# Edge gather in 16 chunks of 128 columns with two buffers, in place of 32 chunks of 64 with three

### What is the reference?

```python
M = Bc * Nc                                   # 16384 nodes
h = (x_flat @ W_gat).reshape(M, HEADS, NUM_EXPERTS)
...
e = leaky_relu(a_src[src] + a_dst[dst], 0.2)   # 262144 edges and one loop per node
e_max = segment_max(e, dst, num_segments=M)
ee = jnp.exp(e - e_max[dst])
denom = segment_sum(ee, dst, num_segments=M)
alpha = ee / (denom[dst] + 1e-16)
agg = segment_sum(h[src] * alpha[:, :, None], dst, num_segments=M) ...
...                                           # scores of agg choose two of four experts per node
for ei in range(NUM_EXPERTS):
    hh = jax.nn.gelu(x @ W1[ei] + b1[ei], approximate=False)
    out = out + g[..., None] * (hh @ W2[ei] + b2[ei])
```

### What does the change do?

A chunk becomes 128 columns wide and the ring gets two buffers in place of three, so it holds 256 columns instead of 192. A chunk now takes a whole group of the feed-forward layer: ScalarE does all four activation steps of the group, for both lanes, ahead of the chunk's exponential; VectorE adds both halves of the biases after the chunk; SyncE stores both halves and loads the next group's input after each chunk. TensorE's program and the number of gathers stay.

```diff
--- before.py
+++ after.py
@@ -25,7 +25,7 @@
 Y_STEPS=dict(pe=["h0","h1","y0","h2","y1","h3","y2","y3"], act=[f"g{e}" for e in range(4)], dve=["b0","b1"])
 NE=262144; EC=NE//P
 RC=EC
-CW=64; NCH=RC//CW; NB=3
+CW=128; NCH=RC//CW; NB=2
 OOB=float(1<<20)
 BIG=1e30
 ROW=24
@@ -299,8 +299,8 @@
             for j in range(NCH):
                 sp.wait_ge(s_sum,j+1)
                 sp.dma_start(sums3[:,j*CW:(j+1)*CW,:],rch[:,j%NB,:,:]).then_inc(s_sst[j%NB],16)
-                y_store(j//2,j%2)
-                if j%2 and j+1<NCH: y_load((j+1)//2)
+                for q in range(2): y_store(j,q)
+                if j+1<NCH: y_load(j+1)
             for q in range(2):
                 for l in range(2): sp.wait_ge(s_yst[q][l],16*GI)
             yv=yd.rearrange("(n p) f -> p n f",p=P)
@@ -840,9 +840,9 @@
             ended(act,GL,G_STEPS,GI)
 
             for j in range(NCH):
-                for u in range(2*(j%2),2*(j%2)+2):
+                for u in range(4):
                     for B in YL:
-                        need(act,B,Y_STEPS,j//2,f"pe:h{u}")
+                        need(act,B,Y_STEPS,j,f"pe:h{u}")
                         A.activation(B.hT[:,u%2,:],B.ps[u%2][:,:],ACT.Gelu,bias=lb1[:,u:u+1]).then_inc(B.act,1)
                 act.wait_ge(s_xa,j+1)
                 A.activation(xe,xe,ACT.Exp).then_inc(s_xd,1)
@@ -1254,7 +1254,7 @@
                 lk(last)
                 V.tensor_copy(carry[:,b,:],R[:,CW-1,:]).then_inc(s_sum,1)
                 dve.wait_ge(s_sum,j+1)
-                bias1(j//2,j%2)
+                for q in range(2): bias1(j,q)
 
             cr=carry[:,(NCH-1)%2,:]
             V.tensor_copy(rowx[:,0,:],cr[:,0:20])
```

### What does the profiler show before the change?

The page is one execution under the profiler, slowest core; times in us unless marked ns, Lnnn a source line. Parts: engine busy times, 40 slices in busy tenths (PEclk is TensorE's granted clock), DMA queues, the critical chain, the costliest instruction groups (busy, mean ns, idle before and its releaser), DMA issues.

```text
span 6177.3 us, 72150 instructions
## 1 busy us (share of the span) xinstructions
PE 2620.6 (42%) x28363; PEld 1928.6 (31%) x28363; DVE 2330.9 (38%) x4995; ACT 1257.0 (20%) x2749; POOL 2692.2 (44%) x2593
## 2 busy tenths in 40 slices
PE   5666766766789688864310110210221101102300
PEld 5666656655422266754210100100111001101200
DVE  7754555556734577681011110101221100101336
ACT  2332333332333344441100000000110000000100
POOL 0000000000154500005677777777577777776763
PEclk9888888888688799985555555555555555555555
DMA  0021122221366404001111111111111111111123
GB/s 29 5 35 30 24 35 35 33 35 26 64 147 160 119 1 28 0 0 26 47 28 24 21 24 19 21 24 22 26 37 26 22 21 21 26 19 19 46 51 106
DMA packets 317185, 229.32 MB, mean 37 GB/s; under 512 B 178046, under 2 KB 264879, under 8 KB 314607
## 3 DMA queue, kind: packets, MB, share of 16 engines
q1 hardware_dynamic: 213582, 179.40, 13.6%
q0 software_dynamic: 82016, 33.49, 5.2%
q10 hardware_dynamic: 21344, 13.11, 0.8%
HBM read 153.09 MB, written 72.71 MB: 37 GB/s over the span
## 4 chain that ended last, share of the span: by engine, by line
PE 30%; issue 25%; another core or an unknown queue 21%; DVE 17%; ACT 5%; DMA 1%; POOL 1%; ACTq 0%; SPq 0%; DVEq 0%; POOLq 0%
PE bank L387 29%; DVE arena L1253 2%; DVE arena L1190 1%; POOL arena L375 1%; DVE arena L1195 1%; DMA arena<-gate_rows 1%; DVE arena L1343 1%; ACT arena L846 1%; DVE arena L946 1%; DVE arena L947 1%; DVE arena L1055 0%; DVE ln_stat L1054 0%; DVE arena L1193 0%; DVE arena L1061 0%
## 5 line engine op out<-in xcount | busy, mean ns | idle before, releaser
L387 PE MATMUL bank<-arena 64*64 64x64 f32 (+12 forms) x26246 | 2333.9, 287 | 3014.2 <-issue 1091.1
L387 PEld LDWEIGHTS bank<-arena 64*64 64x64 f32 (+5 forms) x26246 | 1663.8, 163 | 3670.3 <-issue 1710.3
L375 POOL DMA_INDIRECT arena<-node_table,arena x2048 | 2147.6, 1049 | 727.1 <-issue 644.5
L352 POOL MEMSET arena<- 128x512 f32 x1 | 0.5, 529 | 1521.4 <-DVE h_res L1039 1521.4
L1227 DVE TENSOR_TENSOR arena<-bank,arena 128x512 f32<-128x512 f32 x64 | 43.3, 690 | 1434.5 <-remote 1168.6
L846 ACT ACTIVATE arena<-bank,arena 128x512 f32<-128x512 f32 x128 | 87.0, 687 | 2271.2 <-remote 967.8
L367 POOL DMA_INDIRECT edge_dst_terms<-arena,start_idx x128 | 125.8, 983 | 722.8 <-DVE arena L1215 683.0
L387 PE MATMUL bank<-ident,arena 128*128 128x128 f32 (+2 forms) x2048 | 294.5, 316 | 178.6 <-ACT arena L817 81.1
L387 PEld LDWEIGHTS bank<-ident,arena 128*128 128x128 f32 (+2 forms) x2048 | 262.5, 189 | 213.1 <-DVE arena L1196 107.4
L1129 DVE TENSOR_TENSOR arena<-arena 128x512 f32<-128x512 f32 x256 | 170.2, 691 | 180.1 <-PE bank L387 99.9
L356 POOL DMA_INDIRECT arena<-row_pivots,pivot_row_idx x128 | 132.7, 1036 | 224.0 <-DVE pivot_row_idx L1101 109.4
(11 more groups left out here) (352 smaller groups left out, 2624.5 us busy)
## 6 DMA issues: line engine op xcount, KB each, us to landing
arena<-gate_rows SPq DMA_DIRECT2D x256, 256.0 KB
arena<-node_table,arena POOLq DMA_INDIRECT x2048
sums_sorted<-arena SPq DMA_DIRECT2D x32, 768.0 KB
expert_out<-arena SPq DMA_DIRECT2D x64, 256.0 KB
arena<-expert_out SPq DMA_DIRECT2D x16, 1024.0 KB
sort_exchange<-arena SPq DMA_DIRECT2D x14, 1024.0 KB, 3.9
arena<-in_x_dram ACTq DMA_DIRECT2D x34, 256.0 KB, 3.4
edge_dst_terms<-arena SPq DMA_DIRECT2D x1, 4096.0 KB, 21.6
```

Source lines behind the costliest of these rows:

```text
L375: G.indirect_dma_start(out=rch[:,j%NB,c,:],out_offset=None,in_=tbl, in_offset=bass.IndirectOffsetOnAxis(ap=gidx[:,j*CW+c:j*CW+c+1],axis=0) ...
L387: mm=lambda o,a,b,st=True,sp_=True: nc.tensor.matmul(o,a,b,start=st,stop=sp_,skip_group_check=True)
```

### What were the times without the change?

| what | value |
|---|---|
| measured median of 3 | 6188.28 us |
| profiled execution, its time | 6178.98 us |
| profiled execution, its span | 6177.3 us |
| TensorE matmul busy | 2620.6 us (42%) |
| VectorE busy | 2330.9 us (38%) |
| GpSimd busy | 2692.2 us (44%) |
| ScalarE busy | 1257.0 us (20%) |
| gathers of line 375 | first at 3018.5 us, last at 5891.9 us |

### Faster or slower?

Run time went up by 0.78%.

| | before | after |
|---|---|---|
| median | 6187.09 us (4 runs) | 6240.22 us (4 runs, 6232.51 to 6243.5) |
| profiled execution, its span | 6177.3 us | 6230.8 us |

The ratio after to before is 1.0078, with a 95% interval of 1.0058 to 1.0098: slower, and the medians are 53 us apart. The gathers by line answer to the earlier trace rows; the view of GpSimd's waits over the same stretch follows (engine and line, releaser: us in total, times, longest).

The account below looks back on a forecast made before the run. From about 3018 us the kernel was taken as bound by GpSimd's gathers. 6188 + 12 (waits) + 12 (tail) + 5 (unfinished group) = 6217 us; predicted 6215 us, range 6150 to 6290.

Parts of the forecast that it names:

- the floor: GpSimd's 2048 gathers, busy plus issue: all stay after the change, so 2792 us stays.
- the layer lags behind them: Second feed-forward layer behind the gathers: a group takes 224 us against 179 for 128 gathers, lagging about 45 us.
- the equal slack of both rings: Buffer ring: two chunks of 64 ahead before, one chunk of 128 after, both near 179 us.
- the waits in the loop: GpSimd's waits for the store that frees a buffer: about 95 us in place of 82.6, so +12 us.
- The reason given: For the waits: each chunk's exponential stands behind all four activation steps, and one late chunk holds back 128 gathers.
- the tail: Last chunk after the gathers: longer scans, wider operations and a store of twice 768 KB, about +12 us.
- an unfinished group: End of the loop: the last feed-forward group may still be unfinished, some 5 us.
- fewer VectorE instructions: VectorE in the gather stage: halving its instructions gains nothing, since it idles most of this stage.
- The forecast rival: Halved VectorE instructions speed a third of the gathers (-100 us), waits shrink, about 6100 us; faster by over 0.3%: 0.22.
- The sum: Whole kernel: 6188 + 12 + 12 + 5 = 6217 us.

Follow-up runs that it names:

- the thinned layer: Three of four 128-token tiles of each second-weight product left out of the woven layer, in both kernels: before 6150.39 us, after 6158.83 us.

### Why was the prediction right in direction and too small?

The main cause of the loss: the second feed-forward layer, whose 16 groups are woven into GpSimd's 2048 gathers, runs slower than they do, 224 us a group against about 179 us for 128 gathers, so it lags; after the change this lag makes GpSimd wait 31.7 us more inside the loop (114.3 against 82.6) and 44.8 us more behind it (63.6 against 18.8). With three quarters of the layer's second products left out, so that it keeps up, the waits for a buffer are 0 with either chunk width, those behind the loop are 29.5 and 30.7 us, and the two kernels are 8 us apart instead of 53.

- **That GpSimd's 2048 gathers are the floor and that the layer lags behind them.** This held. The lag, from the end of a chunk's last gather to its finished sums, grew by 40 to 45 us per group, and GpSimd stopped at a lag of about 200 us in both kernels, as the equal slack of both rings foretold.
- **That the floor stays at 2792 us.** Nearly: 2777.0 us. But it is no constant: it was 2840.1 us in the kernel before with the thinned layer, where nothing waited for a buffer at all, and 2811.4 to 2824.6 in the other kernels with less waiting. Waits that go away come back in part as slower gathers. In both kernels with the thinned layer a gather comes every 1.40 us from the third group of 128 on; in the kernel after, its stops left out, every 1.26 to 1.35 us from the eighth group on, about where the stops begin.
- **That the waits in the loop grow by 12 us.** They grew by 31.7. The reason given, the exponential behind all four activation steps, was right: with the exponential moved after two steps they were 35.6 us with one stop, not 114.3 with three. What was missed is the catching up. Before, one stop frees TensorE for the two groups that are due, and the lag is back at 27 us; after, it goes back only to 131 to 135. Behind each of its three stops the first three of the next group's four activation steps start within 17 to 19 us, but the fourth starts 48 to 49 us behind the third, and the exponential, and so the chunk, waits for it. The next stop is then three chunks away.
- **That the tail costs +12 us for the wider chunk and some 5 for an unfinished group.** This is the step that failed, in its size and in how it was divided; together with the waits it is why 27 us were forecast and 53 measured. The wait behind the loop grew by 44.8 us. The wider chunk as such costs about 7 us of it, by an estimate from the thinned kernels (18.8 and 26.0 us, once VectorE's idle time on the last chunk is taken off). The unfinished group, put at 5 us, costs the other 38: TensorE finished the group before last 16 us after the last gather was issued, and the last group's input, 48 of its 80 recorded matmuls (21.8 us) with the activation steps, and the exponential came after that. In the kernel before, the last group's activation steps were done 40 us ahead of the last gather. That this was its phase and not its chunk width is shown by the kernel before with a fourth buffer: its end cost 61.4 us.
- **That fewer VectorE instructions bring nothing.** That they bring anything is not shown. The gathers were 15.1 us less in all, but with the layer thinned in both kernels, where the wide chunks save VectorE the same instructions, they were 3.0 us more (2843.1 against 2840.1). The forecast rival, 100 us from faster gathers, did not come.
- **The sum.** The waits grew by 76.5 us in all, against 29 forecast for waits and tail. That the total came out only 53 us slower, this near to the forecast, is owed in part to the 24 us from the first gather and the gathers, which no step of the forecast had; of these the 8.8 us ahead of the loop are luck.

What stays open: which part of the 53 us is owed to the place of the exponential on the clock as a whole, as the kernel with it moved had a ratio of 1.0057 against 1.0078 with overlapping intervals; why TensorE falls to 2.80 us a matmul while GpSimd gathers, and why it falls sooner behind a stop in the kernel after than in the kernel before; and why a gather is recorded at 0.95 us in one stretch and at 1.09 in another. No run isolated these.

### What carries over to other kernels?

When a side task is woven into a loop at a slower pace than the loop's own, the time depends on the lag: write it down per iteration (ready less due), see where it is reset and where it stands at the end, because whatever is left there is paid in full. A deeper ring does not remove such a lag; three wide buffers in place of two moved the bill to the end, 127.1 us behind the loop, and the kernel took 6277.35 us. And put the step that the loop's chain needs ahead of the side task's steps in the queue of a shared engine: that alone took the waits in the loop from 114.3 to 35.6 us, though slower gathers took back 47.6 of the 81 us saved in all, and the gain in time is not certain. Before a change of chunk or ring is called good or bad, ask where the lag would stand at the loop's end: the wait there grew by 44.8 us here.

### What was not expected of the hardware?

- TensorE is slow beside GpSimd's gathers and quick without them. With 80 recorded matmuls a group takes 28.83 us with no gathers and 224 us in the slow pace, though the granted clock is 0.50, its lower level of 1.2 GHz, in both. Behind a stop it stays quick for a while although gathers are running again. In the kernel before, where gathers went on at 4458.96, a whole group came quickly, and the step that waits for its last matmuls bears this out:

```profile
4461.50 28.84 PE L387 MATMUL bank<-arena 64*128 64x512 f32 x80 [13.85 <-DMA arena<-xT_d]
...
4493.77 1.29 DVE L1227 TENSOR_TENSOR arena<-bank,arena 128x512 f32<-128x512 f32 x2
```

- Its records can run ahead of what it hands over. In the kernel after, where gathers went on at 4461.04, 62 matmuls are recorded within 25.00 us. The fourth activation step needs only the first 48, yet it starts only at 4533.70 and 4539.30, once for each of the group's two halves, 48 us behind the third step:

```profile
4466.34 25.00 PE L387 MATMUL bank<-arena 64*128 64x512 f32 x62 [23.45 <-DMA arena<-xT_d]
...
4485.40 0.69 ACT L846 ACTIVATE arena<-bank,arena 128x512 f32<-128x512 f32 x1 [0.74 <-PE bank L387]
4533.70 0.69 ACT L846 ACTIVATE arena<-bank,arena 128x512 f32<-128x512 f32 x1 [47.61 <-issue]
4539.30 0.69 ACT L846 ACTIVATE arena<-bank,arena 128x512 f32<-128x512 f32 x1 [4.92 <-remote]
...
4541.30 1.06 ACT L848 ACTIVATE arena<-arena 128x1024 f32<-128x1024 f32 x1
```

From 4485.40 to 4539.30 are 20 recorded matmuls, 2.7 us each: the slow pace. Behind the other two stops of this kernel ScalarE is idle ahead of its fourth step for as long, 48.31 and 47.64 us.

- A gather that is issued during VectorE's prefix scans ends with them. After, the timeline shows one of 5.87 us within the 20 scans:

```profile
3550.86 9.03 DVE L1253 TENSOR_TENSOR_SCAN arena<-arena 128x128 f32<-128x128 f32 x20
...
3554.85 5.87 POOL L375 DMA_INDIRECT arena<-node_table,arena  x1 [0.30 <-issue]
```

It ends at 3560.72, the scans at 3559.89. The same holds for all 12 chunks of this kernel whose scans met gathers: the longest gather took 4.42 to 5.95 us and ended 0.8 us behind the last scan. The Trainium skill, "SBUF — State Buffer", section "Who interferes with whom", says that a VectorE instruction with two SBUF inputs contends with a GpSimd instruction that reads SBUF, and that the ports they share are "an exclusive lock". The trace agrees that a gather beside the scans is held up; it was held over some eleven scans of 0.45 us and not over one. No run here takes the scans away.

- A wider scan is cheap: 20 scans of 128 columns took 9.03 us, against 5.82 us for 20 of 64 in the kernel before where they ran back to back.
